# Linear attention in a four-part layer on eight cores: another order for k and v, one swap operation, constant and eps through a matmul

**Trace summary.** How to read it: one execution, slowest core, us unless ns; L and a number is a source line. 1 busy time by engine, 2 the same in 40 slices (tenths; PEclk the granted TensorE clock), 3 DMA queues, 4 the chain that set the end, 5 groups by cost and what they waited for, 6 DMA issues and landing times.

```text
span 126.7 us, 2587 instructions; the slowest of 8 cores (125.6 to 126.7 us)
## 1 busy us (share of the span) xinstructions
PE 119.0 (94%) x892; PEld 111.3 (88%) x892; DVE 89.0 (70%) x294; ACT 75.6 (60%) x189; POOL 42.5 (34%) x68
## 2 busy tenths in 40 slices
PE   6899999999999999999998999999999997999980
PEld 6798899999999999978896878889798996999970
DVE  0068366343999989965777989999998987886022
ACT  4351956656567369668791867778592922873220
POOL 6043549953673400023754424050323051000011
PEclk9999999999999999999999999999999999999998
DMA  4999994734499997000000000000000000000001
GB/s 67 223 316 305 369 311 170 244 83 175 138 301 272 334 327 290 0 0 3 5 3 0 0 0 3 0 5 0 3 0 0 5 0 0 0 0 5 0 0 41
DMA packets 2463, 12.66 MB, mean 100 GB/s; under 512 B 273, under 2 KB 657, under 8 KB 2194
## 3 DMA queue, kind: packets, MB, share of 16 engines
q1 hardware_dynamic: 2450, 12.49, 31.8%
HBM read 12.36 MB, written 0.13 MB: 99 GB/s over the span
## 4 chain that ended last, share of the span: by engine, by line
PE 85%; DVE 4%; DMA 3%; issue 2%; ACT 2%; POOL 1%; POOLq 0%
PE bank L469 11%; PE bank L368 11%; PE bank L373 10%; PE bank L369 10%; PE bank L378 5%; PE bank L597 4%; PE bank L628 3%; DMA first<-in_first 3%; PE bank L604 3%; PE bank L572 3%; PE bank L362 2%; PE bank L653 2%; PE bank L681 2%; PE bank L687 1%; PE bank L654 1%
## 5 line engine op out<-in xcount | busy, mean ns | idle before, releaser
L356 POOL TENSOR_TENSOR rs<-mv,minus_half 128x1 f32<-128x1 f32 (+1 forms) x18 | 10.7, 603 | 55.3 <-DVE mv L332 55.3
L810 ACT ACTIVATE g<-bank,router 128x256 f32<-128x256 f32 x32 | 15.1, 473 | 13.9 <-PE bank L373 13.9
L1103 DVE SCALAR_TENSOR_TENSOR p<-bank,router,g 128x256 f32<-128x256 f32 x32 | 15.3, 478 | 11.0 <-ACT g L810 9.4
L1325 POOL TENSOR_TENSOR w1lo<-expert,w1hi 128x512 fp32r<-128x512 f32 x14 | 17.7, 1286 | 10.5 <-ACT w1hi L756 10.4
L368 PE MATMUL bank<-x1hi,w1hi 128*128 128x256 f32 x64 | 20.8, 324 | 0.4 <-ACT x1hi L762 0.4
L469 PE MATMUL bank<-expert,p 128*128 128x128 f32 x128 | 19.5, 277 | 0.0
L373 PE MATMUL bank<-x1lo,w1hi 128*128 128x256 f32 x64 | 18.3, 285 | 0.0
L369 PE MATMUL bank<-x1hi,w1lo 128*128 128x256 f32 x64 | 18.2, 284 | 0.0
L469 PEld LDWEIGHTS bank<-expert,p 128*128 128x128 f32 x128 | 17.0, 191 | 0.2
L378 PE MATMUL bank<-mean_of 128*128 128x128 f32 x98 | 15.6, 305 | 1.0 <-POOL rst L1305 1.0
L378 PEld LDWEIGHTS bank<-mean_of 128*128 128x128 f32 x98 | 14.4, 223 | 1.0 <-POOL rst L1305 1.0
(11 more groups left out here) (209 smaller groups left out, 283.8 us busy)
## 6 DMA issues: line engine op xcount, KB each, us to landing
expert<-in_expert SPq DMA_DIRECT2D x7, 768.0 KB, 9.2
tern<-in_tern SPq DMA_DIRECT2D x1, 2816.0 KB, 20.2
att_w<-in_att_w SPq DMA_DIRECT2D x1, 1536.0 KB, 10.7
late<-in_late SPq DMA_DIRECT2D x1, 887.5 KB, 16.0
expert<-in_expert SPq DMA_DIRECT2D x1, 512.0 KB, 6.1
first<-in_first SPq DMA_DIRECT2D x1, 256.0 KB, 3.7
second<-in_second SPq DMA_DIRECT2D x1, 256.0 KB, 4.0
expert<-in_expert SPq DMA_DIRECT2D x1, 256.0 KB, 7.1
```

Of the source, the lines that this page charges most:

```text
L356: nc.gpsimd.tensor_tensor(rs[:, t:t + n], mv[:, t:t + n, 1], minus_half[:, 0:n], ALU.pow).then_inc(steps.sem, 1)
L810: nc.scalar.activation(g[:, s % 2, :], gate_bank[s % 2][:, 0:N], ACT.Gelu_apprx_tanh, bias=router[:, at:at + 1]).then_inc(moe_gelu, 1)
L1103: nc.vector.scalar_tensor_tensor(out=p[:, e % 2, j, :], in0=up_bank[s % 2][:, 0:N], scalar=router[:, at:at + 1], in1=g[:, s % 2, :], op0=A ...
L1325: nc.gpsimd.tensor_tensor(w1lo[:, e % W1SETS, half], expert[:, e % SLOTS, EXPERT["w1"]][:, half], w1hi[:, e % W1SETS, half].bitcast(F32), ...
```

**Old kernel.**

| what | us |
|---|---|
| median of 3 runs | 128.78 |
| lowest of the runs | 128.23 |
| time of the profiled execution | 128.48 |
| span of the profile, slowest of 8 cores | 126.7 |
| PE busy, of the span | 119.0 (94%) |
| DVE busy | 89.0 (70%) |
| ACT busy | 75.6 (60%) |
| POOL busy | 42.5 (34%) |

**Reference program.**

```python
def linear_attention(x, Wq, bq, Wk, bk, Wv, bv, g, bb):
    q = gelu(x @ Wq + bq) + 0.21
    k = gelu(x @ Wk + bk) + 0.21
    v = x @ Wv + bv
    q_r = rope(q)          # q * cos + (q with neighbours swapped, signed) * sin
    k_r = rope(k)
    # split into 16 heads of 8 features
    kmean = mean of k over the tokens
    z = 1 / (q . kmean + 1e-06)
    kv = k_r^T v / n
    out = (q_r kv) * z
    return layernorm(out + x, g, bb)
```

**Modification.** k and v are scaled in separate operations of 128 elements: k of a tile straight after the tile is normalised, both v after the first k is turned and ahead of the second. k is turned with the cosine part first, and its swap is one operation that reads each pair backwards. ScalarE takes k's Gelu before the copy of nF, and writes hF for both tiles at once; TensorE takes the k mean of a tile ahead of its q. The 0.21 added to q and the 1e-6 of z come out of one more matmul (a constant 0.21 matrix by kmh_eps, sent to both tiles), so the sums on GpSimd and ScalarE for it and the add on VectorE go; VectorE makes kmh_eps by one more operation of 16 elements, and takes both parts of the second q after kvm. In the router eps is set ahead in the statistics, and two operations go.

```diff
@@ -118,7 +118,7 @@
 
 def handed_act(i):
 
-    return [("sumF", T), ("nF0", 1), ("k0", 1), ("nF1", 1), ("k1", 1)] if i < L else [("lastF", T)]
+    return [("sumF", T), ("k0", 1), ("nF0", 1), ("k1", 1), ("nF1", 1)] if i < L else [("lastF", T)]
 
 
 def build(nc, a, out):
...
@@ -289,16 +289,16 @@
                          *[x for j in GELU_ORDER for x in ((f"gelu{j}", 1), *((f"tap{at}", 1) for at in POOL2.get(j, ())))],
                          *handed_act(0))
         conv_vec = Steps(sem("conv_vec"), ("tap1", TAPS), ("q_bias", 1), ("tap2", len(VEC2)), ("both", 1), ("q_bias_sw", 1),
-                         *norm_steps(before=("sum",), ends=("apply", "kv"), order=staggered))
+                         *norm_steps(before=("sum",), ends=("apply", "k"), order=staggered))
         conv_pool = Steps(sem("conv_pool"), ("tap1", TAPS - 1), ("tap2", len(pool2) - 1), ("rstd", T))
-        att_pe = [Steps(sem(f"att_pe{i}"), ("q", T), ("kmean", 1), ("kvm", 1), ("den", T), ("o0", 1), ("h_t0", 1), ("o1", 1),
+        att_pe = [Steps(sem(f"att_pe{i}"), ("q0", 1), ("kmean", 1), ("q1", 1), ("kvm", 1), ("den", 1), ("o0", 1), ("h_t0", 1), ("o1", 1),
                         ("h_t1", 1), *handed_pe(i + 1)) for i in range(L)]
-        att_act = [Steps(sem(f"att_act{i}"), ("q0", 1), ("qsw0", 1), ("q1", 1), ("qp1", 1), ("qsw1", 1), ("hF0", 1), ("hF1", 1),
+        att_act = [Steps(sem(f"att_act{i}"), ("q0", 1), ("qsw0", 1), ("q1", 1), ("qsw1", 1), ("hF", 1),
                          *handed_act(i + 1)) for i in range(L)]
-        att_vec = [Steps(sem(f"att_vec{i}"), ("k0", 3), ("k1", 3), ("kmh", 1), ("q0", 2), ("qc1", 1), ("kvm", 1), ("qs1", 1),
-                         ("den", 1), ("z", 1), *norm_steps(before=("oz", "sum"), order=staggered,
-                                                           ends=("apply", "kv") if i + 1 < L else ("apply",))) for i in range(L)]
-        att_pool = [Steps(sem(f"att_pool{i}"), ("kr0", 1), ("qp0", 1), ("rstd", T)) for i in range(L)]
+        att_vec = [Steps(sem(f"att_vec{i}"), ("turned0", 2), ("v0", 1), ("v1", 1), ("turned1", 2), ("kmh", 1), ("kmh_eps", 1),
+                         ("q0", 2), ("kvm", 1), ("q1", 2), ("z", 1), *norm_steps(before=("oz", "sum"), order=staggered,
+                                                           ends=("apply", "k") if i + 1 < L else ("apply",))) for i in range(L)]
+        att_pool = [Steps(sem(f"att_pool{i}"), ("kr0", 1), ("rstd", T)) for i in range(L)]
         ffn_pe = Steps(sem("ffn_pe"), ("up", T * FC), ("down", T), ("T", T))
         ffn_act = Steps(sem("ffn_act"), ("gelu", T * FC))
 
...
@@ -623,37 +623,40 @@
                 was_act = att_act[i - 1] if i else conv_act
                 pe.wait_ge(q_scaled, i + 1)
                 for t in range(T):
+                    pe.wait_ge(was_act.sem, was_act.after(f"k{t}"))
+                    mm = nc.tensor.matmul(kmean, kg[:, t, :], mean_of[:, 0:1], start=(t == 0), stop=(t == T - 1))
+                    if t == T - 1:
+                        mm.then_inc(m.sem, 1)
                     pe.wait_ge(was_act.sem, was_act.after(f"nF{t}"))
                     for n in range(2):
                         mm = nc.tensor.matmul(q_bank[t][:, tile(n)], q_w[:, i, tile(n)], nF[:, tile(t)], start=True, stop=True)
                     mm.then_inc(m.sem, 1)
 
-                    pe.wait_ge(was_act.sem, was_act.after(f"k{t}"))
-                    mm = nc.tensor.matmul(kmean, kg[:, t, :], mean_of[:, 0:1], start=(t == 0), stop=(t == T - 1))
+                pe.wait_ge(pool.sem, pool.after("kr0"))
+                pe.wait_ge(vec.sem, vec.after("v0"))
+                nc.tensor.matmul(kvm_bank[:, 0:D], kr0[:], kv_p[:, 0, D:2 * D], start=True, stop=False)
+                pe.wait_ge(vec.sem, vec.after("v1"))
+                pe.wait_ge(vec.sem, vec.after("turned1", 0))
+                nc.tensor.matmul(kvm_bank[:, 0:D], kc[:, 1, :], kv_p[:, 1, D:2 * D], start=False, stop=False)
+                pe.wait_ge(vec.sem, vec.after("turned1", 1))
+                nc.tensor.matmul(kvm_bank[:, 0:D], ks[:, 1, :], kv_p[:, 1, D:2 * D], start=False, stop=True).then_inc(m.sem, 1)
+
+                pe.wait_ge(set_pool.sem, set_pool.after("c21"))
+                pe.wait_ge(vec.sem, vec.after("kmh_eps"))
+                nc.tensor.matmul(den.rearrange("p (t h) -> p t h", t=T), c21[:], kmh_eps[:].unsqueeze(1).to_broadcast([P, T, HEADS]),
+                                 start=True, stop=False)
+                for t in range(T):
+                    pe.wait_ge(act.sem, act.after(f"q{t}"))
+                    mm = nc.tensor.matmul(den[:, t * HEADS:(t + 1) * HEADS], qg[:, tile(t)], kmh[:], start=False, stop=(t == T - 1))
                 mm.then_inc(m.sem, 1)
 
-                pe.wait_ge(pool.sem, pool.after("kr0"))
-                nc.tensor.matmul(kvm_bank[:, 0:D], kr0[:], kv_p[:, 0, D:2 * D], start=True, stop=False)
-                pe.wait_ge(vec.sem, vec.after("k1", 2))
-                nc.tensor.matmul(kvm_bank[:, 0:D], kc[:, 1, :], kv_p[:, 1, D:2 * D], start=False, stop=False)
-                nc.tensor.matmul(kvm_bank[:, 0:D], ks[:, 1, :], kv_p[:, 1, D:2 * D], start=False, stop=True).then_inc(m.sem, 1)
-
-                pe.wait_ge(vec.sem, vec.after("kmh"))
-                for t in range(T):
-                    if t == 0:
-                        pe.wait_ge(pool.sem, pool.after("qp0"))
-                    else:
-                        pe.wait_ge(act.sem, act.after("qp1"))
-                    nc.tensor.matmul(den[:, t * HEADS:(t + 1) * HEADS], qp[:, tile(t)], kmh[:], start=True, stop=True).then_inc(m.sem, 1)
-
                 pe.wait_ge(vec.sem, vec.after("kvm"))
                 for t in range(T):
-                    if t == 1:
-                        pe.wait_ge(vec.sem, vec.after("qs1"))
+                    pe.wait_ge(vec.sem, vec.after(f"q{t}", 1))
                     nc.tensor.matmul(o_bank[t][:, 0:D], qc[:, tile(t)], kvm[:], start=True, stop=False)
                     nc.tensor.matmul(o_bank[t][:, 0:D], qs[:, tile(t)], kvm[:], start=False, stop=True).then_inc(m.sem, 1)
 
-                    pe.wait_ge(act.sem, act.after(f"hF{t}"))
+                    pe.wait_ge(act.sem, act.after("hF"))
                     nc.tensor.transpose(h_bank[t][:, tile(t)], hF[:, tile(t)], ident).then_inc(m.sem, 1)
 
                 if i + 2 < L:
...
@@ -836,14 +839,14 @@
                 if 1 <= i < L - 1:
                     keep_kv(i + 1)
                 for t in range(T):
+                    if i < L:
+                        act.wait_ge(vec.sem, vec.after(f"k{t}"))
+                        nc.scalar.activation(kg[:, t, :], kv_p[:, t, 0:D], ACT.Gelu).then_inc(m.sem, 1)
                     act.wait_ge(pe.sem, pe.after("hT", t))
                     if i < L:
                         nc.scalar.copy(nF[:, tile(t)], turn_bank[t][:, tile(t)]).then_inc(m.sem, 1)
                     else:
                         gained(i, t, turn_bank[t]).then_inc(m.sem, 1)
-                    if i < L:
-                        act.wait_ge(vec.sem, vec.after(f"kv{t}"))
-                        nc.scalar.activation(kg[:, t, :], kv_p[:, t, 0:D], ACT.Gelu).then_inc(m.sem, 1)
 
             keep_kv(0)
             keep_kv(1)
...
@@ -878,24 +881,18 @@
             handed(0, conv_act, conv_pe, conv_vec)
 
 
-            act.wait_ge(set_pool.sem, set_pool.after("offset"))
             act.wait_ge(conv_vec.sem, conv_vec.after("q_bias_sw"))
             for i in range(L):
                 m, pe = att_act[i], att_pe[i]
                 was_act = att_act[i - 1] if i else conv_act
                 for t in range(T):
-                    act.wait_ge(pe.sem, pe.after("q", t))
+                    act.wait_ge(pe.sem, pe.after(f"q{t}"))
                     for n, dst in enumerate((qg, qsg)):
                         nc.scalar.activation(dst[:, tile(t)], q_bank[t][:, tile(n)], ACT.Gelu,
                                              bias=q_bias[:, n * L + i:n * L + i + 1]).then_inc(m.sem, 1)
-                        if (t, n) == (1, 0):
-
-                            act.wait_ge(m.sem, m.after("q1"))
-                            nc.scalar.activation(qp[:, tile(1)], qg[:, tile(1)], ACT.Identity, bias=offset[:, 0:1]).then_inc(m.sem, 1)
-
-                for t in range(T):
-                    act.wait_ge(was_act.sem, was_act.after(f"nF{t}"))
-                    gained(i, t, nF).then_inc(m.sem, 1)
+
+                act.wait_ge(was_act.sem, was_act.after(f"nF{T - 1}"))
+                nc.scalar.activation(hF[:], nF[:], ACT.Identity, scale=col("gain", i), bias=col("shift", i)).then_inc(m.sem, 1)
                 split_tern(i + 1)
                 handed(i + 1, m, pe, att_vec[i])
 
...
@@ -995,20 +992,15 @@
                 dve.wait_ge(route_pe.sem, route_pe.after("h"))
                 for t in range(T):
                     nc.vector.bn_stats(rst[:, t, 0:6], hidden[t]).then_inc(route_vec.sem, 1)
-                after("stats", T - 1)
```

(102 more changed lines are left out.)

**Predicted.** TensorE's queue was taken to bound the four attention layers: 0.12 + 0.11 + 0.17 - 0.12 = 0.28 us a layer, 1.1 us in four, giving 127.6 us, with a range of 126.5 to 128.6 us.

**After the run.** The kernel now needs 0.88% less time.

The kernel takes 127.31 us (median of 6 runs, 127.05 to 127.54), against 128.43 us for the kernel before, measured beside it (median of 6 runs, 128.23 to 128.78 and one of 141.55); the ratio is 0.9912, with a 95% interval of 0.9894 to 0.9931. The span of the profile falls from 126.7 to 125.6 us, and the profiled execution took 127.39 us. In some runs of the experiments the cores of one die had a lower granted TensorE clock (0.97 to 0.98 of full speed) and took longer; the ratios leave such runs out, the medians do not.

The account below looks back on a forecast made before the run.

Parts of the forecast that it names:

- The k mean ahead of q: In each attention layer's TensorE queue, the first k mean moves ahead of the q product, saving 0.12 us a layer.
- The wait ahead of kr0: TensorE's step of kr0 took 0.33 us against 0.22; 0.11 us a layer was called waiting for the second turned k.
- The wait ahead of kc: TensorE's step of kc took 0.39 us against 0.22; 0.17 us a layer was called waiting for the second turned k.
- The matmul for constant and eps: One more TensorE matmul in front of the output, estimated to cost 0.12 us a layer from the k mean's row.
- The swap in one operation: On VectorE, k's swap as one operation, among the reasons for an earlier second turned k; no size of its own.
- The fear of a later nF: ScalarE does k's Gelu before nF, so both q products start some 0.3 us later per layer, giving 129.0 us.
- The router's shorter statistics and the joined hF: Said to end before what waits for them, or run while TensorE works through the experts; counted as nothing.

**Why the prediction was right, and which of its terms were not.**

The prediction held that TensorE's queue bounds an attention layer, that its waits for the turned k go, and that the layer falls from 6.87 us by 0.28 us, 1.1 us in all, to 127.6 us. Measured: 6.57 us a layer, 0.30 us less, and 127.31 us against 128.43 us, 1.12 us less. The sum was right; two of its four terms were mis-sized, and that they cancelled was luck.

**The main cause.** The queue of products behind the norm starts 0.13 us earlier, and its wait of 0.17 us for the second turned k closes. The new order does both: without the swap in one operation and the product for constant and eps it brings 0.21 of the 0.30 us. Before, the product of the second tile's kc began 0.39 us behind that of kr0, the first tile's turned k, where 0.22 us is the unhindered spacing, and the output waited 0.20 us more for kvm, the product of turned k and v. The wait of kc came from VectorE: the swap of the second k stood beside GpSimd's sum that makes kr0 and took 0.63 us for two halves that took 0.36 us for the first tile, and kc itself took 0.40 us in place of 0.28 us beside GpSimd's add of 0.21 to q. After the change both v are scaled beside GpSimd's sum, out of PSUM, and aren't held up: 0.60 us for the two, and 0.59 to 0.61 us in runs without GpSimd beside them. With v moved behind the second turned k, the swap took 0.54 us in place of 0.28 us and the layer 6.80 us; with GpSimd's sum taken away as well, it took 0.29 us, and the layer was 6.57 us plus the 0.22 us of the product put in its place. So the collision is shown for the new kernel with v moved, by removing one partner; for the kernel before it is read from its trace, where the same operations overlap.

The Trainium skill, SBUF — State Buffer, in its section Who interferes with whom, states that GpSimd shares a port pair with VectorE, an exclusive lock, and that a VectorE operation with two SBUF inputs contends for it with a GpSimd operation that reads SBUF. The trace agrees: ks reads kg and the sine from SBUF and was held up (0.54 us for 0.28 us), v reads one input from PSUM and was not. Which port it is, no run here shows.

**The k mean ahead of q, put at 0.12 us.** Right in size: the queue starts 1.06 us behind the normalised tile and not 1.19. With the old order of k mean and q, and of the copy of nF and k's Gelu, put back, the layer took 6.77 us: 0.20 us more, of which 0.16 us is the later start of the queue, where TensorE stands idle for 0.17 us ahead of q. But the kernel before did not wait like that. There TensorE began with q 0.01 us behind turning the second tile, and had waited 0.23 us for VectorE to normalise that tile. VectorE starts on it 0.65 us behind the first tile before (82.86 to 83.51) and 0.52 us after, as it scales only k between the two, and the k mean then fills the time until nF is copied. So the 0.13 us needs both edits: with k scaled alone and the old order put back the queue starts at 1.22 us, no earlier than before. The new order without k scaled alone was not run.

**The wait ahead of kr0, put at 0.11 us.** There was none in the layer that was read, nor in the two beside it. The prediction put it down to the second turned k, but kr0 is the sum of the first. The chain showed 0.33 us for this step and 0.22 us for its neighbour, but the weight loads show kr0's product 0.23 us behind the k mean's, the unhindered spacing. Only in the first of the four layers was it 0.07 us late. A product with one column ends sooner behind its load than one with 128, and the chain, which counts ends, puts the difference on the step that follows.

**The wait ahead of kc, put at 0.17 us.** Right, and gone.

**The matmul for constant and eps, put at 0.12 us of cost.** Wrong twice. It takes 0.22 us of the queue, as the products with one and with 128 columns do here. But it doesn't cost that: the output used to wait 0.20 us for kvm behind the denominators, and the new product runs in that time. With constant and eps put back on GpSimd, ScalarE and VectorE, the layer took not less but 6.67 us, 0.10 us more. In the faster order the denominators then wait 0.24 us for GpSimd's add, which took 0.70 us beside VectorE, but little of that reaches the output, which waits for kvm anyway: it comes some 0.04 us later, and with GpSimd's add in time it comes just as late, behind ScalarE's add for the second tile. The other 0.05 us or so lie in sum, statistics and power behind the output, and why is not shown. The prediction counted GpSimd's add as gone but gave none of these a price.

**The swap in one operation.** It was among the reasons given for an earlier k. Alone it took 0.39 us off the four layers, 0.33 us of it in the first and the fourth, where it met GpSimd's operations at another moment. With the order in place it gave nothing (6.67 against 6.66 us a layer, both without the product for constant and eps). So it is another way to part of the same gain, and not a gain on top.

The sum, with what the loads show: 0.13 us (the queue reaches kr0 earlier, counted from the normalised tile) + 0 + 0.17 - 0.22 + 0.20 (kvm's wait filled) = 0.28 us; the remaining 0.02 to 0.03 us lie behind the output, where sum, statistics and power took 2.00 us and not 2.03. Of these, 0.02 us are GpSimd's first power operation, which took 0.57 us in the four kernels with the adds of 0.21 on GpSimd and ScalarE and 0.55 us in the four without; the cause is open.

**The fear of a later nF** (both q products 0.3 us later) did not come true: q's load starts 1.28 us behind the normalised tile and not 1.19 us, and TensorE does the first k mean in that time.

**The router's shorter statistics and the joined hF**, for which nothing was counted, show no gain: the four layers are 1.14 us shorter and the kernel 1.12 us faster, which leaves nothing for the router, and from the output to the next sum a layer takes 0.83 us where it took 0.82. The start of the first layer differs by 1 us among the cores of one run, so a gain of some hundredths in the router would not be seen.

The parts don't add up one by one: moving v behind the second turned k costs 0.23 us, undoing the k mean's place 0.20 us, undoing constant and eps 0.10 us, 0.53 us in all for a gain of 0.30 us. Each of these kernels has a wait that the kernel before did not have, so none of the three figures is a share of the gain.

**What to carry to other kernels.**

Where VectorE and GpSimd work side by side, put VectorE operations that read PSUM beside GpSimd's, and those with two SBUF inputs in front or behind: moving two such operations was worth 0.23 us a layer here. Price a small matmul by the spacing of the weight loads, and ask first whether the queue stands waiting at that place, as then it costs nothing. When several edits shorten one in-order queue, judge each by undoing it with the rest in place as well as alone: the swap alone saved 0.39 us over four layers and nothing beside the new order.

**What the runs showed of the hardware.**

Which of VectorE and GpSimd loses can turn on hundredths of a microsecond. With the swap alone changed, VectorE's kc took 0.41 us and GpSimd's add for q 0.54 us where GpSimd started 0.02 us ahead, and 0.28 and 0.67 us where VectorE started 0.01 us ahead. The Trainium skill, SBUF — State Buffer, section Who interferes with whom, states: "Issue order, not op shape, decides who blocks." These two layers agree with it. The recorded starts don't always tell the order, though: with constant and eps put back into the new kernel, GpSimd's add started 0.03 us ahead of VectorE's qc, and yet qc took 0.28 us and the add 0.70 us.

A product of fp32 with one column, with 32 and with 128 takes the same 0.22 us of TensorE's queue when the next follows at once; in each case its two weight loads start 0.11 us apart. The chain of waits gave 0.12 us for the one with one column.
